# Attention prologue: queries projected before the keys, K's bias added in the evacuation, one global maximum of the first scores as the softmax shift

### Which function is being tuned?

```python
x = x + xattn(layernorm(x), ctx, ctx, ...)      # ctx: 12544 tokens x 256
# inside xattn, 16 heads of 16 dimensions
q = split_heads(query @ Wq.T + bq)              # 128 queries
k = split_heads(ctx @ Wk.T + bk)                # 12544 keys
v = split_heads(ctx @ Wv.T + bv)
energy = einsum('bhqd,bhkd->bhqk', q, k) / sqrt(16)
out = softmax(energy) @ v @ Wo.T + bo
```

### What was edited?

The prologue is reordered: Q is projected ahead of K, its high parts are stacked from SyncE's queue and its low part from GpSimd's. K's bias is added where ScalarE and VectorE evacuate K, in every chunk, in two instructions of 128x256 where there was one of 128x512. The query-major scores are gone; the first two score groups of chunk 0 are made once, without a shift, and VectorE takes one maximum of all of them: along the rows, through a transpose, along one row, spread back by a matmul. Chunk 0's exponentials get it as ScalarE's bias; from chunk 1 it is the shift row of the stacked queries. TensorE's warm-up matmuls read a tile that VectorE sets, not the identity.

```diff
-            sp.dma_start(ident[:, :], A["ident"]).then_inc(ident_in, 16)
             sp.dma_start(wk[:, :, :], A["wk"]).then_inc(wk_in, 16)
             load_context(peeled(0))
-            sp.dma_start(bk[:, :, :], A["bk"]).then_inc(wk_in, 16)
+            sp.dma_start(ident[:, :], A["ident"]).then_inc(ident_in, 16)
...
+            sp.wait_ge(q_hi_ready, 2)
+            stack_q(sp, q_hi, 0, q_stacked).then_inc(q_stacked, 16)
+            stack_q(sp, q_hi, 1, q_stacked).then_inc(q_stacked, 16)
+            sp.wait_ge(first_set, 2)
+            stack_k(peeled(0))
             load_context(peeled(2))
+            sp.wait_ge(stacks_set, 2)
+            stack_k(peeled(1))
+            load_context(peeled(3))
+            sp.wait_ge(rows_ready, 1)
+            sp.wait_ge(scored, 4)
+            load_shift(shift_in)
...
@@ TensorE
+            pe.wait_ge(first_set, 1)
             warm_up(WARM_UP[0])
+            pe.wait_ge(ident_in, 16)
             begin_to_turn(1, scores[0])
             warm_up(WARM_UP[1])
-            pe.wait_ge(wk_split, 1)
-            project_k(peeled(0))
             pe.wait_ge(xn_T_ready, 1)
...
             last.then_inc(q_done, 1)
+            pe.wait_ge(wk_split, 1)
+            project_k(peeled(0))
             project_k(peeled(1))
-            times_bk(v_ps[0:H, 0, 0:NQ]).then_inc(qb_done, 1)
             pe.wait_ge(wv_split, 1)
-            pe.wait_ge(qb_split, 1)
             project_v(peeled(0))
-            pe.wait_ge(stacked[0], 16 * STACK)
-            pe.wait_ge(q_stacked, 16 * STACK * Q_PARTS)
-            pe.wait_ge(bias_in, 32 * Q_PARTS)
-            for half in range(2):
-                for n in range(2 * GP // 2):
-                    j, g = 2 * half + n // 2, n % 2
-                    for s in range(2):
-                        at = 512 * half + n * TK
-                        last = pe.matmul(scores[s][:, at:at + TK], q_stack[:, s, j, g, :],
-                                         k_stack[0][:, j, g, 0:TK], start=True, stop=True)
-                last.then_inc(max_scored, 1)
+            pe.wait_ge(q_stacked, 16 * (STACK - 1) * Q_PARTS)
+            pe.wait_ge(q_lo_stacked, 16 * Q_PARTS)
+            for i in (0, 1):
+                score(peeled(0), i)
             project_v(peeled(1))
-            pe.wait_ge(max_read, 4)
-            turn_maxima().then_inc(max_turned, 1)
-            pe.wait_ge(shift_ready, 1)
-            warm_up(WARM_UP[3])
-            pe.wait_ge(shift_in, 16 * Q_PARTS)
+            pe.wait_ge(max_read, 1)
+            pe.transpose(acc[0:1, 0, :], top_row[:, :], ident[:, :]).then_inc(max_turned, 1)
+            pe.wait_ge(top_ready, 1)
             pe.wait_ge(pool_const, 1)
+            pe.matmul(acc[:, 1, 0:1], one_row[:, :], top_all[:, :], start=True, stop=True).then_inc(top_spread, 1)
...
                     weigh(k, i, begin=(k.number == 0 and i == 0))
+                if k.number == 0:
+                    pe.wait_ge(shift_in, 16 * Q_PARTS)
@@ ScalarE
-                return act.activation(k_hi[par][:, :, :], k_ps[par][:, :, :], ACT.Copy)
+                for g in range(2):
+                    last = act.activation(k_hi[par][:, g, :], k_ps[par][:, g, :], ACT.Identity, bias=bk[:, g:g + 1])
+                return last
...
-                    exp_scores(i).then_inc(exped, 1)
+                    exp_scores(i, shift[:, 0:1] if k.number == 0 else None).then_inc(exped, 1)
@@ VectorE
-                return dve.tensor_tensor(k_lo[par][:, :, :], k_ps[par][:, :, :], k_hi[par][:, :, :], ALU.subtract)
+                for g in range(2):
+                    last = dve.scalar_tensor_tensor(out=k_lo[par][:, g, :], in0=k_ps[par][:, g, :],
+                                                    scalar=bk[:, g:g + 1], in1=k_hi[par][:, g, :],
+                                                    op0=ALU.add, op1=ALU.subtract)
+                return last
...
-            for half in range(2):
-                dve.wait_ge(max_scored, half + 1)
-                for s in range(2):
-                    at = 8 * s + 4 * half
-                    dve.tensor_reduce(mx[:, at:at + 4], scores[s][:, 512 * half:512 * half + 512]
-                                      .rearrange("p (h n) -> p h n", h=4), AX_X, ALU.max).then_inc(max_read, 1)
+            for i in range(2):
+                dve.wait_ge(scored, i + 1)
+                last = dve.tensor_reduce(top[:, i:i + 1], scores[i][:, :], AX_X, ALU.max)
+            chain(last)
+            dve.tensor_reduce(top_row[:, :], top[:, :], AX_X, ALU.max).then_inc(max_read, 1)
+            dve.wait_ge(max_turned, 1)
+            dve.tensor_reduce(top_all[:, :], acc[0:1, 0, :], AX_X, ALU.max).then_inc(top_ready, 1)
+            dve.wait_ge(top_spread, 1)
+            dve.tensor_scalar(neg_top[:, :], acc[:, 1, 0:1], -1.0, None, ALU.mult).then_inc(neg_top_ready, 1)
+            dve.wait_ge(neg_top_ready, 1)
+            dve.tensor_scalar(shift[:, :], neg_top[:, :].bitcast(F32), DH ** -0.5, None, ALU.mult).then_inc(shift_ready, 1)
+            dve.tensor_copy(neg_max[:, :], neg_top[0:H, :].bitcast(F32).broadcast_to([H, NQ])).then_inc(rows_ready, 1)
             lower_context(peeled(2))
```

More of the change, by code:

```diff
@@ L40 @@
 STACK = 3
-SHIFT_ROW, BIAS_HI_ROW, BIAS_LO_ROW = (PARTS * n + STACK for n in range(3))
+SHIFT_ROW = STACK
 INNER = 512
@@ L51 @@
 LOWEST = -3e38
-WARM_UP = (5, 3, 5, 8)
+WARM_UP = (9, 2)
 WARM = (10, 5, 9)
@@ L84, in perceiver_block @@
         bq = sb("bq", [P, 2])
-        bk = sb("bk", [P, 2, H])
+        bk = sb("bk", [P, 2])
         bv2 = sb("bv2", [P, CT, D])
         bo = sb("bo", [P, D])
-        q_T = sb("q_T", [P, 2, NQ])
         q_hi = sb("q_hi", [P, 2, NQ], F32R)
@@ L101, in perceiver_block @@
         neg_max = sb("neg_max", [H, NQ], F32R)
-        qb_hi = sb("qb_hi", [H, NQ], F32R)
-        qb_lo = sb("qb_lo", [H, NQ], F32R)
+        top = sb("top", [P, 2])
+        top_row = sb("top_row", [P, 1])
+        top_all = sb("top_all", [1, 1])
+        one_row = sb("one_row", [1, P])
+        neg_top = sb("neg_top", [P, 1], F32R)
+        shift = sb("shift", [P, 1])
         acc_sb = wv_acc[:, 1, :, :].rearrange("p k n -> p (k n)").rearrange("p (a q) -> p a q", q=NQ)
@@ L179, in perceiver_block @@
         q_done = sem("q_done")
-        q_hi_ready, q_lo_ready, q_stacked, bias_in = (sem(n) for n in (
-            "q_hi_ready", "q_lo_ready", "q_stacked", "bias_in"))
+        q_hi_ready, q_lo_ready, q_stacked = (sem(n) for n in ("q_hi_ready", "q_lo_ready", "q_stacked"))
+        bk_in, first_set, q_lo_stacked = sem("bk_in"), sem("first_set"), sem("q_lo_stacked")
         stacks_set = sem("stacks_set")
-        max_scored, max_read, max_turned, shift_ready, shift_in = (sem(n) for n in (
-            "max_scored", "max_read", "max_turned", "shift_ready", "shift_in"))
+        max_read, max_turned, top_ready, top_spread, neg_top_ready, shift_ready, rows_ready, shift_in = (
+            sem(n) for n in ("max_read", "max_turned", "top_ready", "top_spread", "neg_top_ready", "shift_ready",
+                             "rows_ready", "shift_in"))
         acc_copied, acc_turned, attn_ready, attn_turned, attn_T_ready, wo_done = (sem(n) for n in (
@@ L207, in perceiver_block @@
         x_begun, gate_ready, b_u_ready, c_gated = (sem(n) for n in ("x_begun", "gate_ready", "b_u_ready", "c_gated"))
-        q_T_ready = sem("q_T_ready")
-        qb_done, qb_rounded, qb_split = sem("qb_done"), sem("qb_rounded"), sem("qb_split")
         b_half, b_turned, b_whole, b_placed = sem("b_half"), sem("b_turned"), sem("b_whole"), sem("b_placed")
@@ L234, in perceiver_block, with copy_k, stack_q @@
         SIDE = [slice(P // 2 * s, P // 2 * (s + 1)) for s in range(2)]
-        def stack_q(eng, part, rows):
+        def copy_k(eng, part, rows, par, copied):
+            eng.dma_start(k_stack[par][rows:P:PARTS, :, :, :].rearrange("i j g n -> i j (g n)").bitcast(F32),
+                          part[par][:, :, :].rearrange("p g n -> p (g n)").bitcast(F32)).then_inc(copied, 16)
+        def stack_q(eng, part, rows, landed):
             for s in range(2):
@@ L242, in stack_q @@
                 if s == 0:
-                    last.then_inc(q_stacked, 16)
+                    last.then_inc(landed, 16)
             return last
@@ L313, in load_context @@
                              ).then_inc(raw_in[k.par], 16)
-            def copy_k(part, rows, par, copied):
-                sp.dma_start(k_stack[par][rows:P:PARTS, :, :, :].rearrange("i j g n -> i j (g n)").bitcast(F32),
-                             part[par][:, :, :].rearrange("p g n -> p (g n)").bitcast(F32)).then_inc(copied, 16)
             def copy_k_hi(par, copied):
-                copy_k(k_hi, 0, par, copied)
-                copy_k(k_hi, 2, par, copied)
+                copy_k(sp, k_hi, 0, par, copied)
+                copy_k(sp, k_hi, 2, par, copied)
             def copy_k_lo(par, copied):
-                copy_k(k_lo, 1, par, copied)
+                copy_k(sp, k_lo, 1, par, copied)
```

(132 more changed lines are left out.)

### What does the profiler show before the change?

The page is one execution under the profiler, slowest core; times in us unless marked ns, Lnnn a source line. Parts: engine busy times, 40 slices in busy tenths (PEclk is TensorE's granted clock), DMA queues, the critical chain, the costliest instruction groups (busy, mean ns, idle before and its releaser), DMA issues.

```text
span 405.6 us, 13541 instructions
## 1 busy us (share of the span) xinstructions
PE 388.3 (96%) x5408; PEld 363.1 (90%) x5408; DVE 187.9 (46%) x244; ACT 265.9 (66%) x344; POOL 336.4 (83%) x244
## 2 busy tenths in 40 slices
PE   6589999999999999999999999999999999998987
PEld 6589999999999999999999999999999999877966
DVE  5243344624282565354435744453447443126773
ACT  3228686867677777767686868686868685763651
POOL 6017999999999999999999999999999999995010
PEclk9889999999999999999999999999999999999999
DMA  7736668676665764765737656658395564793000
GB/s 179 245 112 237 198 218 288 238 280 201 215 227 170 244 259 155 263 197 207 264 112 302 233 180 224 198 206 293 115 310 204 197 219 151 246 381 112 2 0 14
DMA packets 36351, 82.08 MB, mean 202 GB/s; under 512 B 5425, under 2 KB 7009, under 8 KB 33265
## 3 DMA queue, kind: packets, MB, share of 16 engines
q1 hardware_dynamic: 32560, 59.50, 42.5%
q0 software_dynamic: 3360, 22.11, 16.5%
q10 hardware_dynamic: 416, 0.29, 0.3%
HBM read 42.79 MB, written 0.13 MB: 106 GB/s over the span
## 4 chain that ended last, share of the span: by engine, by line
PE 87%; DVE 5%; ACT 3%; issue 2%; ACTq 2%; DMA 1%; DVEq 0%
PE scores L460 25%; PE acc L475 23%; PE v_ps L446 17%; PE k_ps L429 17%; ACTq L250 1%; ACTq L239 1%; DVE probs L1080 1%; PE acc L505 1%; PE k_ps L717 1%; ACT probs L740 1%; PE scores L711 1%; DMA x_tok<-x_dram 1%; PE k_ps L701 0%; DMA q_stack<-neg_max 0%; DVE xn_tok L940 0%
## 5 line engine op out<-in xcount | busy, mean ns | idle before, releaser
L740 ACT ACTIVATE probs<-scores 128x1024 f32<-128x1024 f32 x196 | 190.1, 1025 | 91.9 <-PE scores L460 91.9
L460 PE MATMUL scores<-q_stack,k_stack 128*128 128x256 f32 x784 | 116.2, 290 | 2.0 <-ACT probs L740 1.8
L460 PEld LDWEIGHTS scores<-q_stack,k_stack 128*128 128x128 f32 x784 | 100.7, 189 | 12.7 <-issue 9.5
L1239 POOL TENSOR_TENSOR prod<-down_y,stage_w 128x1024 f32<-128x1024 f32 x40 | 96.7, 2441 | 1.6 <-DMA stage_w<-down_w_dram 0.7
L1239 POOL TENSOR_TENSOR prod<-up_y,stage_w 128x1024 f32<-128x1024 f32 x40 | 96.8, 2440 | 0.9
L475 PE MATMUL acc<-probs,v_sb 128*32 128x128 f32 x3136 | 95.8, 274 | 0.0
L896 DVE TENSOR_TENSOR c_lo<-raw,c_hi 128x512 fp32r<-128x512 f32 x49 | 89.5, 1826 | 5.6 <-ACT c_hi L737 5.6
L910 DVE TENSOR_TENSOR v_sb<-v_ps,bv 128x512 f32<-128x512 f32 x49 | 33.9, 692 | 123.3 <-PE acc L475 123.3
L475 PEld LDWEIGHTS acc<-probs,v_sb 128*32 128x32 f32 x3136 | 82.6, 110 | 6.8
L901 DVE TENSOR_TENSOR k_lo<-k_ps,k_hi 128x512 fp32r<-128x512 f32 x49 | 33.8, 689 | 56.2 <-ACT k_hi L726 56.2
L1244 POOL TENSOR_TENSOR up_y<-prod 128x512 f32<-128x512 f32 x40 | 54.6, 1386 | 1.6
(11 more groups left out here) (156 smaller groups left out, 310.5 us busy)
## 6 DMA issues: line engine op xcount, KB each, us to landing
k_stack<-k_hi SPq DMA_DIRECT2D x98, 256.0 KB, 2.5
raw<-ctx_dram SPq DMA_DIRECT2D x49, 256.0 KB, 2.7
k_stack<-k_lo SPq DMA_DIRECT2D x49, 256.0 KB, 2.5
stage_w<-up_w_dram POOLq DMA_DIRECT2D x10, 1024.0 KB, 6.1
stage_w<-down_w_dram POOLq DMA_DIRECT2D x10, 1024.0 KB, 5.9
up_y<-w_exp_dram SPq DMA_DIRECT2D x2, 512.0 KB, 6.1
down_y<-w_con_dram POOLq DMA_DIRECT2D x2, 512.0 KB, 5.9
in_w<-in_w_dram SPq DMA_DIRECT2D x1, 1024.0 KB, 6.0
```

Source lines behind the costliest of these rows:

```text
L460: last = pe.matmul(scores[i % 2][:, j * 2 * NQ:(j + 1) * 2 * NQ], k_stack[par][:, j, g, t * TK:(t + 1) * TK], q_stack[:, :, j, g, :], star ...
L740: return act.activation(probs[i][:, :, :].rearrange("p h q -> p (h q)"), scores[i % 2][:, :], ACT.Exp, scale=DH ** -0.5)
L1239: last = pool.tensor_tensor(prod[a][:, :], y[:, :], stage_w[n % 2][:, a, :], ALU.mult)
```

### How long did it take before?

| | before |
|---|---|
| median of 3 runs | 408.0 us (407.62 to 408.91) |
| profiled execution | 407.4 us |
| span in its profile | 405.6 us |
| granted TensorE clock, mean | 0.992 |
| TensorE matmul busy | 388.3 us (96%) |
| ScalarE busy | 265.9 us (66%) |
| VectorE busy | 187.9 us (46%) |
| GpSimd busy | 336.4 us (83%) |
| chain that ended last, by engine | PE 87%, DVE 5%, ACT 3%, issue 2%, ACTq 2%, DMA 1% |

### What was expected?

The prediction took TensorE to bound the loop: chunk 2's K projection 6 to 7 us earlier, less 1 us for a lower clock and perhaps a little for the shift row, net 5.3 us, giving 402.7 us, range 400.6 to 405.6.

### What happened to the run time?

The edit saved 0.9% of the run time.

| | before | after |
|---|---|---|
| median (lowest to highest), 7 runs each | 408.8 us (407.62 to 409.63) | 405.06 us (403.51 to 407.06) |
| ratio, 95% interval | | 0.991 (0.9889 to 0.9932) |
| profiled execution, its span | 407.4, 405.6 us | 406.86, 405.1 us |
| granted TensorE clock, mean | 0.992 | 0.987 |
| ScalarE / VectorE / GpSimd busy | 265.9 / 187.9 / 336.4 us | 273.9 / 206.5 / 336.5 us |

The change made the kernel 3.7 us faster. The profiled execution of after is one of its slower ones (406.86 us at a mean granted clock of 0.987; the two fastest of the seven took 403.51 and 404.08 us at 0.996), so its span shows only 0.5 us of that; it shows well where a larger gain went.

The account below looks back on a forecast made before the run.

Parts of the forecast that it names:

- TensorE bounds the loop, so what the prologue gains comes off the end one for one: Whole kernel: TensorE limits the loop, so bringing the steady loop forward shortens the run equally; net 5.3 us.
- Chunk 2's K projection 6 to 7 us earlier: End of the prologue: this projection, at 29.67 us before, was to start near 23 us.
- The first scores: Prologue, chunk 0: expected at about 16 us, some 4.5 us earlier than 20.66 us, once K's low part has landed.
- q's four issues: Prologue, after Q's evacuation to about 9.3 us: four stacking issues at the old 0.95 us each, to 13.1 us.
- The maxima: Prologue, after the first scores: maxima of two 128x1024 tiles, as long as four of 128x512, 2.5 us.
- the six short steps: Prologue, after the maxima: row maximum, transpose, spread and two scalings, 0.2 to 0.6 us each, about 2.5 us with handovers.
- The shift: Prologue, after maxima and short steps: known near 22 us, with chunk 2's K projection starting near 23 us.
- 1 us given back to a lower clock in chunk 0: Start of the loop: TensorE has no warm-up left there, so 1 us of the gain is subtracted.
- The shift row's DMA ends within 1 us of chunk 0's end: Chunk 0's end: the shift row lands this close to it and may cost a little more; no size given.
- The split K evacuation stays hidden: Every loop chunk: 0.1 to 0.2 us added on ScalarE and VectorE, covered by their waits of 91.9 and 56.2 us.
- the rival account: Loop: split K evacuation delays exponentials, TensorE waits 0.2 us in 49 chunks, 9.8 us, ending at 412.5 us; slower given 0.07.
- GpSimd idles 13.54 us at the tail, so it has more slack than the shift: Tail: GpSimd starts hardly earlier, but its 13.54 us of idle time exceeds the time by which the loop moves forward.

### Why the gain was smaller than the head start, and where the prediction went wrong

**The main cause.** The loop takes 49 chunks of 256 context tokens. The new prologue brought the start of chunk 1 forward by 7.45 us, more than the forecast needed. The loads of the feed-forward layer did not come forward with it, so most of that was given back. In the profiled execution chunk 1 took 12.71 us instead of 6.86, since chunk 4's context was queued behind 1 MB of up weights that the change had moved from the prologue to just behind the shift row (the row of the stacked queries that carries the maximum); ScalarE, which works in order, waited 6.88 us for it. With these loads issued 10 us earlier chunk 1 took 7.21 us, but the kernel still took 404.43 us, because chunk 5's context then landed after 8.53 us, beside GpSimd's first megabyte, and GpSimd's last multiplications met the layer normalization behind the loop. With GpSimd started 5 us earlier as well, the kernel took 399.72 us, a ratio of 0.9793 against 0.991 for the change as it was made, with chunks 1 and 2 at full speed and 44.07 us behind the loop. So the loads' and GpSimd's timing, together, held back about 5 us. GpSimd was not started earlier without moving the up weights, so the two shares are not separated.

**Point by point.**

- *TensorE bounds the loop, so what the prologue gains comes off the end one for one.* This step failed. Of 7.45 us at chunk 1's start, 1.60 were left at chunk 2's (41.15 against 42.75 us), as TensorE waited 3.66 us for exponentials, and these stood behind ScalarE's wait for chunk 4's context.
- *Chunk 2's K projection 6 to 7 us earlier.* Right in kind, too small: it was 8.56 us earlier (21.11 against 29.67). The first scores came at 15.58 us, forecast for 16, though not for the reason given: q's four issues took 2.58 us, not 3.8, and what ended the wait was K's low part, 4.10 us from issue to landing. The maxima were sized well, 2.36 us against 2.5. The terms that were mis-sized stand behind them: the six short steps took 1.7 us from the maxima's end to the first exponential against 2.5, and two stretches of 1 us that the sum leaves unnamed, ahead of the maxima and behind the shift, took 0.75 and 0.74. The shift was forecast near 22 us and was there at 20.37.
- *1 us given back to a lower clock in chunk 0.* Right, in size too: 8.56 us had become 7.45 at chunk 1's start. The granted clock was 0.77 from 21.11 to 28.44 us, and the 12 matmuls of chunk 2's K projection took 2.13 us where the loop's take 1.41.
- *The shift row's DMA ends within 1 us of chunk 0's end.* Right, it had landed by 27.94 us and chunk 0 ended at 28.44, so it did not hold chunk 1 back. What held it back stands behind it on the same queue, and the prediction never looked at it: the up weights' loads kept their place in the program's text, but the waits and copies that used to stand behind them, and the shift row, now stand ahead of them, and chunk 4's context follows them.
- *The split K evacuation stays hidden.* Right. The 44 middle chunks took 299.10 us against 301.31, so the rival account, 0.2 us of waiting in each chunk and 9.8 us in all, did not come about.
- *GpSimd idles 13.54 us at the tail, so it has more slack than the shift.* This step failed. That idle time stands ahead of GpSimd's first work in the mixer, the layer behind the attention; the slack that counts ends earlier, where VectorE's layer normalization behind the loop begins. When the loop ends early enough that the two meet, the stretch behind the loop grows: 48.3 us with the up weights alone moved, 49.6 us with GpSimd begun 6.3 us later, 44.0 to 44.1 us when two of its butterfly stages were left out or when it began earlier. In the profiled execution of the change it took 44.19 us, as that loop ended late.
- *5.3 us in all, 402.7 us.* The measured 3.7 us is what was left of a larger gain, and that 405.06 us still came out inside the forecast's 400.6 to 405.6 is partly luck. 2.21 us of the gain in the trace come from a shorter loop that the prediction did not contain and that no run explains. Without them the time would have been about 407.3 us, an estimate from these two numbers.

How much slack GpSimd had can be read in the timeline of the kernel before: its last butterfly addition, and the first step of the layer normalization that later grew:

```profile
361.80 2.04 POOL L1244 TENSOR_TENSOR down_y<-prod 128x512 f32<-128x512 f32 x2
...
368.28 0.22 DVE L936 SCALAR_TENSOR_TENSOR newton<-rstd,var 128x1 f32<-128x1 f32 x1
```

From 363.84 to 368.28 us are 4.4 us, less than the 5.3 us by which the loop was to end earlier, and GpSimd's own work did not move forward with the loop: its first multiplication began at 39.35 us after the change, against 37.98 before. GpSimd's chain is a second path of almost the same length as the loop's.

The loss at the loop's end, 3.17 us in the profiled execution of after, is another meeting with GpSimd: a 256 KB key copy beside GpSimd's last megabyte landed after 9.02 us. With the mixer's loads held back until that copy had landed it still took 8.07 us; with GpSimd's last two butterfly stages left out TensorE did not wait for it. How often it falls in the executions that were only timed is not known.

### What carries over to other kernels?

When a prologue is shortened, list every load and every side engine whose start is tied to a point of it: what the faster path no longer waits for, it may overtake. Look not only at what a queue's instruction waits for but at the bytes issued ahead of it, above all where the engine that needs them works in order. And read a side engine's slack from its last operation that shares something with the main path, not from its last idle time.

### What did the runs show of the hardware?

Two small VectorE operations each ended only with a GpSimd instruction beside them. In the kernel with GpSimd's loads held back, the 128x1 step of the layer normalization (0.22 us in the profile of the change) took 2.23 us from 364.12 and the next product of two such columns (0.16 us there) 2.07 us from 366.57, ending at 366.35 and 368.64; the two GpSimd multiplications beside them ran from 363.96 to 368.63. A scaling of the same size with one tensor operand, at 366.38 us, kept its 0.15 us. A larger scaling with one tensor operand, 128x256 at 368.68 us, did not: it took 1.22 us beside GpSimd's next addition, 0.41 in the profile of the change. The Trainium skill, in "SBUF — State Buffer", section "Who interferes with whom", says that a VectorE instruction with two inputs in SBUF contends with a GpSimd instruction that reads SBUF, and that the later one blocks until the earlier is done; the trace agrees, with these 2.23 and 2.07 us.

The middle chunks became 0.05 us shorter each (6.80 against 6.85 us) with the same TensorE work, mostly in V's projection (1.37 to 1.41 us against 1.43 to 1.44 in the chain of waits). With GpSimd held back, with the mixer's loads held back, with two butterfly stages left out, and with both groups of loads early, they took 6.79 to 6.80 us as well, so the shorter chunk is no accident of one execution. It adds up to 2.2 us of the result, and no run here explains it.
